# Attention rounds with the order of TensorE's work read from tables

## The edit

The scheduler `round_steps` and its constants are taken out. In its place stand three strings, `FIRST_ORDER`, `ORDER` and `LAST_ORDER`, which give the order of the steps by letter and, after a letter, the PSUM banks that the step takes. A `Plan` reads its steps off the string. The table can hold M and R steps of the following round (`later`), but `LEAD` is 0, so each round holds all of its own. The last part of `ORDER`, behind the last R (`R2`), holds 15 expert steps (F) between the S and V steps, and 8 S stand between that R and the first that needs its rows. The V weights are 17 columns wide (16 of V and one of ones) where they were 32 with zeros, and lie in two buffers, so that GpSimd writes the next round's while this round runs. `o_sum` has two buffers too.

```diff
-BIAS = {"m": 85.0, "s": 135.0, "v": 245.0, "o": 101.0, "f": 152.0, "late": -39.0}
-def round_steps(experts_at=0.0, pace=None):
...
+LEAD = 0
+ORDER = (
+    "M5M3F6M1M4M2M0M5M3M1F42FM6FM0M5FR3M1FM6FM0FM5FM3F16M0M5FGGM3FM4FM0FS5M3M2S4FFM0S5S3M4FR2GF5M3M0VS4M2M1M3S0M2M1"
...
+    "M0S5FS3M2FM1GM5GM0VS3M2M1M6S5VM0S2S4S1O3S5S6M2S0VS4M1S3M5S2S6VS0S1S4M3M5S2VS6S0F31S5S4R2VS6S0S2S5VS4S6FS0S2VV"
+    "S5FS4S6S0S2FFS5S4FS6VS0FS2S5S4VS6S0FS2S5VS4S6FS0S2VS5S4S6S0VS2S5FS4S6VS0FS2S5S4VS6FS0S2S5VS4FS6S0S2VS5S4S6S0V"
+    "S2S5S4FS6VS0FS2S5S4VS6S0FS2S5VS4S6S0S2VS1S3S5S4O6VVO0"
+)
...
 class Plan:
-    def __init__(self, experts_at=0.0, pace=None):
-        self.steps, self.bank, self.before = round_steps(experts_at, pace)
+    def __init__(self, order, lead_in, lead_out):
+        chunks = [(c, 0) for c in range(lead_in, NC)] + [(c, 1) for c in range(lead_out)]
+        streams = {
+            "M": [("M", h, t, j, later) for c, later in chunks for t in range(TPC * c, TPC * c + TPC)
+                  for j in range(c + 1) for h in range(2)],
+            "R": [("R", c, later) for c, later in chunks],
...
+        while i < len(order):
+            x = next(streams[order[i]])
+            i += 1
+            self.steps.append(x)
...
-FIRST, PLAN = Plan(experts_at=SCATTER_NS), Plan()
-LAST = Plan(pace=LAST_PACE)
+FIRST, PLAN, LAST = Plan(FIRST_ORDER, 0, LEAD), Plan(ORDER, LEAD, LEAD), Plan(LAST_ORDER, LEAD, 0)
...
-        v_op = sb("v_op", [P, NT, 2, VW])
+        v_op = [sb(f"v_op{i}", [P, NT, 2, OW]) for i in range(2)]
...
-            def v_operand(r):
-                wait(round_done, r + 1)
-                g.tensor_copy(v_op[:, :, :, 0:DH], v_all[:, :, bass.ds(r * 2 * DH, 2 * DH)]
+            def v_operand(r, par):
+                wait(round_done, r)
+                g.tensor_copy(v_op[par][:, :, :, 0:DH], v_all[:, :, bass.ds(r * 2 * DH, 2 * DH)]
...
-                                last = t.matmul(v_bank[VW * quad:VW * (quad + 1), off:], v_op[:, b, h, :],
+                                last = t.matmul(v_bank[VW * quad:VW * quad + OW, off:], v_op[par][:, b, h, :],
```

More of the change, by code:

```diff
@@ L53 @@
 H_STEPS, Y_STEPS = 2 * DB, SLAB_T * HC
[L57 to L60, removed]
-BIAS = {"m": 85.0, "s": 135.0, "v": 245.0, "o": 101.0, "f": 152.0, "late": -39.0}
-def round_steps(experts_at=0.0, pace=None):
+LEAD = 0
+FIRST_ORDER = (
+    "M0M1M2M3M4M5M6M0M1M2M3M4R5M6M0M1M2M3M4M5M6M0M1M2M3S4M5M6M0M1M4S2M3M2R5M6S0M1S4M3VS0S2S4M5M6M1M3M0M2M5S4VM6M1S4"
+    "M3M0S2S5S4S6S2M1M5S3M4VM6M0S2M1R3S5S4M2M6S0S5M1M4M3VO0S5M2M6M1S4S3VM5M0S4S3S2M6M4VM1S5M3S2M0M6S5M4M1S2VS3S5S0"
+    "M2M6S4S3M1M5S2M0M6VM4M1M3O5VM2S0S6S4S1M3M0S5R6M2M4S1M3M5S0VM6S2M1S0M4M3S2VM5M0M6S2M1M4S3S5M2M0S3S5S6VS3M1M5S4"
+    "S6M2VS0M3S1M4S5S6M2M3M0S1M4VS5S2M6M3S1M0M4VS5M6S2S3M1S0M4M5S6M2M1VM3S4S0S6M5VM2M1M4S3S0S5S6M2VS3R1M0S5S4M6M2M3"
+    "S1VM5M0M4S1M6F2O1VS3M5S0F46FM2M1FS3M5M0FM2FS1M3S5FFM0FM2S1M5M3VGF01GM2M5FS3FM4M2FFS5S6M4M3S2FFS5M4M6FS3F2M5GM4"
+    "M3M6VVM5S4F23M6FM0GM5FFS4S6M0FS5S1FM4FS0S6FM5S1M4VVGGM0M6S5F14M2FFFM0FS6M3M5FM2M0FM6S3FM5FS2S3FFFS0S2M3M6FM5F"
+    "M0FM3FS2M6R5VVM0M2F31S4FFM6S5S0FM4FS2M6S5FS0M4M6S2FS5M4FM0M6M2GM5F4O0VVGM6M3S2S5F40FFS6S1M3M2S5FS6S1FM3VM5M2M6"
+    "S1S3FFS5S1FS2M3M6O5GGVVM1S3M2S6F45FS1FM0M3S2FS6FS1M0S2FS3M6FM1M0FFM2M6M3M1VVS0FM2S6M3S1FS0FS2FM6S3M1FFM0S2M6S3"
+    "VS1FS2S0S3VS6M1S2S0S4M5VS3M6S1S2S5M0VM4M6M3M1S0S2VS5M4F06FM2FS3M1S5FFS4M3FS2M5FS1M4FR3M2M5M1M4GF3VVM2S0S5M1G"
+    "F43FM0M5FFS2S1S0FS6M5M2VS1FM0S5M2FFS6M1GM0M5VM2F61S0FM5S4FM2S0FS4M5FS0M2FS4FS5M0M2VVM4M5M0GS2FM3FM4FS2M5FM0S3F"
+    "FM4S2S5FFM3S0S2FM4S5VS3M0M2S5S1S6VS4S3M0S5M1S2VS6S4F03S1M5FM2FM6FM4S5M1M2VS6FS5M4S1M2FFS6M5M4FM1M2O6GF5VVS4M1"
+    "M0GS2F65FM4M1FFS0FM3S4M2FS1FS0M3S4FS2M1VF03GFS4M1M2FGFS6FS4S1FFR2VVS5S6S4S2FFFS1S5FS6S4VVS2S1FS5FS6S4FFFS2S1S5"
+    "VS6S4S2S1VS0S3F56S4S2VFS1S0S3S4VFS2S1S0S3FVS4S2S1S0FFFFGVS3S4S2S1GVS0S5VS3S4S2S1S6S0O5VS3F42S5S1FFS6VVS0S3S5S1"
+    "FFS6S0FFFS3FS5VVS1S6S0S3FS5FFFS1S6S0VS3FS5S1S6VVFFO0"
+)
@@ new lines @@
+ORDER = (
+    "M5M3F6M1M4M2M0M5M3M1F42FM6FM0M5FR3M1FM6FM0FM5FM3F16M0M5FGGM3FM4FM0FS5M3M2S4FFM0S5S3M4FR2GF5M3M0VS4M2M1M3S0M2M1"
+    "S5M3GM4F02M5FM1FS3M4S6FM5S3M1FFM6M4S3M5VM1S6S3M4FS5M6FS1GM3S4M5O6VS1M3S5M0VR4M6M1GF35FS0M4S2M6FS1FM0M4M2FM1S6"
+    "M0M4VS2S6M1FM0M2VM6S4M1FS0M2S6FM4S1M0FM2S6FS4M1FM0S6M2FM4FM1M0M6S2VM4S1FS2M0FM6M1S4FS2VS0S6S4M2S1VR0M6S3S5S4M2"
+    "M1M0VS6S3S5M2O4M1S0M6S3M2M5VS0M3M4S1VM6S2F50FM1S3S4FM2M6FS3FS1M4M2FM3S6FM1FM4GM2M6M3F1VM4M2M5S6VM3S4S1O2S6F54"
+    "M3M1FM6GM2VM3S1FM0S6FM2S1M3FFM6M0S1S2FFM3GM6M1VM2F03M6GFFFM5S1FS4M2FS6M1FM5M4FM2S6FM1FM5M6M4VR2S1M5S6FM4FS2M1F"
+    "M5M6S4FFM2S1M5S4FS6VS2M1S4M5VM6S2S0M3S4M1S5M2S6S0VM3S4F15M2FM6S0M3VM2S4S6M0FFS3M4FS2M6FM0S3FS4M2FGM6M0F3M2M4V"
+    "M6M0S1M2VM4F63M0M1GFS2S4FM5S0M2S1FS4FM5S0M2S1VM4S0S5M1FS2FM0M4FS5M1M2VM0M5GS4GM1VS2M6F04FS5M1FM3S6M2M1FS5FM3F"
+    "S6M2S5S1VR3O6S2M5S1M3VS6M2S1M5FS3FM6M2S1FFM5M3S1S6VVM2M1S6FS5M3M2FM1S6FS5M3FM2S6FFS1S5M3S6VS2S1S5M0S4M6VS3M2S0"
+    "M1S6S5VS4M2M3S0M1M6VS5M2M4F03S1FM6S5FM2S1S4FM5M6FS1FM2M4FFM5M1GF6O2VS4M5M0S1VM2S5M6F04M1FGFS5M2S6FFM3S5M1FS6FF"
+    "S2GM3M5M1M6VGVS2M3M5F01FFM6M3S4S2FFM5S6M4FS3M2FM5S6FS4M3M2S5VR6M4S3S5M2VS6M4S3M5S2FFM6S4S3FM2M5VM4S6M3S2FM5S6F"
+    "S4M2VS3M6FS5M4FFS2S6S3M4VS5S2M6M0M1S4S3VM5S6S2S0M4M3S1VS5M6S4S2M0M3VM1M5F64S0M2FS3FS1M0M5VS2M3M1S0FS5FM3S2M1F"
+    "M0S5FS3M2FM1GM5GM0VS3M2M1M6S5VM0S2S4S1O3S5S6M2S0VS4M1S3M5S2S6VS0S1S4M3M5S2VS6S0F31S5S4R2VS6S0S2S5VS4S6FS0S2VV"
+    "S5FS4S6S0S2FFS5S4FS6VS0FS2S5S4VS6S0FS2S5VS4S6S0FS2VS5S4S6S0VS2S5FS4S6VS0FS2S5S4VS6FS0S2S5VS4FS6S0S2VS5S4S6S0V"
+    "S2S5S4FS6VS0FS2S5S4VS6S0FS2S5VS4S6S0S2VS1S3S5S4O6VVO0"
+)
@@ new lines @@
+LAST_ORDER = (
+    "M0M1M2M3M4M5F6M0M1M2M3M4M5F06FR1FM2FM3M4FFM5FM1FGM2F34GM5M1FM2FM5FS0M1M2FS6M5S0S1FS2S6M0FM1R2S5S6FM0GM5M1M6F2"
+    "M0M5M1VM3M6GVM0M5F21FM3S6FM4S0M5FS6M3FM0S4S5M6FM3FM0S4FM5M6VF34M0M5GGS2M6FFFM0S1FS2M5FS6M1FM0M2R5O6M1S0S2M5VS0"
+    "M6M2M1FM5S0VM6M0FS2M1FS5M6S2FM0S5M1VS2M6S0M5FS1FM2M6FS0M5M1FS2FS6M0M5VVM2S1F63S4M0FS5M1M2FS4S0FM5FS1M4FS2FM0M5"
+    "S1FGM4M2VGR0M1S5M4M6VS2M0S1M3S4S5S6M0O2F3M1S4S0M5M6VS2M1S5M3S4VS0M6F21M5M3S4FM6FS5M0M3M4VS6M5M0S3FS4FM6S5M3FS0"
+    "M4FM6S5M3M0FM4M5M6VVM3GM0F42S5M6FGFM3M5FS0FFS6M3S1M0S5FFM6M3FFM1S0M5S6FM3FM1S0R6O5VS3S0M1M6FFM5M3FS1M0FM6S5VS3"
+    "S1S0S5M2M4VS6M3M1M2S0S4VM5S6M3S0F41M2S6FFM5M0M3S6VS2M5FS0M6FM3S2FM5S0FS6M2FM3GM0O5F6VS2M3M0M4VGS5M3F60S2M4FFM3"
+    "S1S4FS5FM2S3M1FS4FFM5GGM2M3M1VVM4S5F26S3M1FM0M4S5FS3FFM1S0S5M4VR3M0M1S5FFS4M3M0FS5FM1S4S3FM5M0VM1S4FS3M5FS0M4F"
+    "M1M3S5FM0M4FS1M3M5VS0FS1S4S3VM5M0S1S4S3S2VM6S1S5M4S3S2VM0M1F65FM4M3M0S2VS1M4M2S3FM0FS4M1S2M3FS0FS4M1FM2S3FGGM0"
+    "M4M1M3VM2S0M4S6VS1S3M5M2S0O4S6S1S5M3M2VS0S6S4M1S3M5VS2M0M1S6S5M4VM3S2S0M6F1M5M4M2VS3M0S6M5S4F12S3FFM0S6S4M5M3V"
+    "M0S6FS5FS4M3S6FM0FS5FGGM4M3M6M0R5VVS4M3F16S0M2S5FM4FS3M0S2M5FM4FS3M0M2S5S4VVS3FS5M4M0FS2FM3S5S4FM2FM0FS3M5FFS4"
+    "M2M0S3VS5M4M2S3VM0M5S4S3S2FFFS0S4S5VM3S2S0M4M1M6VS5S3M2S4F01M6FFM5S2S3M6M4VS5S2M6FFM3S4S5M6FM2FS3M4FM6M5GVGM2"
+    "M3M4S6VS0M5S2S3M1O4S6M5S0S2S1VS3M6S4S0M5M2VM1M6F35S4S0M2FFM1M4FS6M0S2VS1M6S4M2M0FFS1S6FS4VR2VS0S1S6S4FFFS2S0F"
+    "S1S6VVS4S2S0FS1S6FFS4FFS2S0VS1S6S4S2VS3S5S0S1VS6S4S2S3O5VS0S1S6S4VS5S2S3S0VS1S6S4S5VS2S3S0S1VS6S4S5S2VS3S0S1S6"
+    "VS4S5S2S3VS0S1S6S4VS5S2S3S0VS1S6S4S5VS2S3S0S1VVO6"
+)
@@ L71, in first, with expert_steps @@
+def expert_steps():
     def first(f):
         return [("X", f)] + [("H", f, 0, s) for s in range(H_STEPS)]
-    experts = first(0)
+    out = first(0)
     for f in range(SLABS):
-        experts += [("H", f, 1, s) for s in range(H_STEPS)]
+        out += [("H", f, 1, s) for s in range(H_STEPS)]
         if f + 1 < SLABS:
[L78 to L230, removed]
-            if x[0] == "H" and x[3] == H_STEPS - 1:
-                gates += [(("G",) + x[1:3] + (h,), pair_banks[h], end + HOP, n_s + 3 * h) for h in range(2)]
-                done[x[:3]] = float("inf")
[L234 to L237, removed]
-            continue
-        cost = {"V": 860, "O": 440, "R": 110, "X": 450}[x[0]]
-        if x[0] == "V" and x[2] >= 2 * x[1]:
-            cost = 400 if x[3] else 800
-        end = start + cost
-        mode = VW if x[0] == "V" else P
-        began, free = start, [end] * 2
-        queue = max(queue, start)
-        spent += cost
-        if x[0] == "V":
-            sums.pop(0)
-            slot_free[n_v % (P_SLOTS // GROUP)] = end + HOP
-            n_v += 1
-            if x[3]:
-                act = max(act, end + HOP) + 520
-                bank_v = act + HOP
-                o_due.append((act + HOP, ("O", x[1])))
-        elif x[0] in "RO":
-            b = take_bank(x, ("W", n_row))
-            n_row += 1
-            if x[0] == "R":
-                maxima.pop(0)
-                dve = max(dve, end + HOP) + 250
-                rows_at[x[1]] = dve + ROW_TRIP
-            else:
-                o_due.pop(0)
-                dve = max(dve, end + HOP) + 1100
-            bank_free[b] = dve + HOP
-        else:
-            experts.pop(0)
-            b = take_bank(x, ("X", x[1]))
-            act = max(act, end + HOP) + 1430
```

(141 more changed lines are left out.)

40 lines of the change are left out of this document (19 added, 21 removed).

## The computation

```python
# x: (1, 4096, 256); 16 heads of 16; 8 experts
xn = layernorm(x)
# attention, causal
q, k, v = split(xn @ in_proj.T)                 # per head
a = softmax(q @ k.T / 4 + causal_mask)          # (16, 4096, 4096), lower half
attn = (a @ v) @ out_proj.T
# mixture of experts: top 2 of 8, capacity 1280 tokens an expert
h = silu(xn_dispatched @ fc1[e].T + b1[e])      # 1024 hidden
y = h @ fc2[e] + b2[e]
ffn = layernorm(xn + gate-weighted sum of y) * gamma + beta
out = x + attn + ffn
```

## Where the time went without the edit

| what | value |
|---|---|
| median of 3 executions | 2651.39 us (2651.25 to 2653.68) |
| profiled execution: time, span | 2645.59 us, 2643.8 us |
| TensorE matmul busy | 2399.4 us, 91% |
| VectorE, ScalarE, GpSimd busy | 63%, 57%, 26% |
| mean granted TensorE clock | 0.89 of full |
| M matmuls (L1070) | x2304, mean 510 ns |
| S matmuls (L1092) | x2304, mean 492 ns |
| V matmuls (L1119) | x4608, mean 645 ns |
| expert matmuls (L1151, L1165) | x2560 each, mean 414 and 383 ns |

### Profiler output for the unedited kernel

One profiled execution on the slowest core, in us unless ns is written; L12 is line 12 of the kernel. 1 busy time (PEld: TensorE's weight loads), 2 busy tenths in 40 slices (PEclk: granted clock), 3 DMA queues, 4 the chain that ended last, 5 costly groups with the idle time before them and its releaser, 6 DMA issues. The chain is left out here.

```text
span 2643.8 us, 55901 instructions
## 1 busy us (share of the span) xinstructions
PE 2399.4 (91%) x17536; PEld 1401.0 (53%) x17536; DVE 1657.1 (63%) x3186; ACT 1500.9 (57%) x3258; POOL 682.7 (26%) x638
## 2 busy tenths in 40 slices
...
GB/s 195 234 80 40 48 19 6 19 64 47 6 2 56 43 35 3 19 64 47 7 2 52 46 35 3 19 57 53 7 2 52 46 35 4 26 24 25 110 95 159
DMA packets 104322, 124.40 MB, mean 47 GB/s; under 512 B 44818, under 2 KB 80148, under 8 KB 102500
## 3 DMA queue, kind: packets, MB, share of 16 engines
...
...
## 5 line engine op out<-in xcount | busy, mean ns | idle before, releaser
L1363 DVE TENSOR_REDUCE part<-bank 128x1 f32<-128x512 f32 (+3 forms) x2304 | 1344.3, 639 | 305.5 <-PE bank L1070 217.3
L933 ACT ACTIVATE zone<-bank 128x512 f32<-128x512 f32 (+3 forms) x2304 | 1121.6, 578 | 671.8 <-PE bank L1092 409.5
L1070 PE MATMUL bank<-k_op,q_op 48*128 48x512 f32 (+3 forms) x2304 | 962.4, 510 | 45.2 <-DMA k_op<-qk_d 16.0
L1092 PE MATMUL bank<-q_op,k_op 50*128 50x512 f32 (+3 forms) x2304 | 747.1, 492 | 42.6 <-DMA q_op<-rows 39.6
L1119 PE MATMUL bank<-zone,v_op 128*32 128x512 f32 (+3 forms) x4608 | 653.7, 645 | 49.1 <-ACT zone L933 48.9
L1070 PEld LDWEIGHTS bank<-k_op,q_op 48*128 48x128 f32 x2304 | 396.9, 195 | 346.9 <-DVE part L1363 95.9
L1092 PEld LDWEIGHTS bank<-q_op,k_op 50*128 50x128 f32 x2304 | 350.4, 209 | 314.8 <-issue 230.9
L1151 PE MATMUL bank<-slab_xt,w_sb 64*128 64x256 f32 x2560 | 418.4, 414 | 32.0 <-ACT slab_xt L963 29.6
L1165 PE MATMUL bank<-w_sb,zone 64*128 64x256 f32 x2560 | 363.2, 383 | 2.3 <-POOL zone L838 1.7
L1151 PEld LDWEIGHTS bank<-slab_xt,w_sb 64*128 64x128 f32 x2560 | 321.3, 202 | 52.4 <-issue 33.3
L836 POOL TENSOR_TENSOR tanh<-tanh,zone 128x512 f32<-128x512 f32 x160 | 204.4, 1278 | 537.7 <-ACT tanh L954 536.6
...
(10 more groups left out here) (120 smaller groups left out, 1364.4 us busy)
## 6 DMA issues: line engine op xcount, KB each, us to landing
...
```

The lines of the kernel that those rows point to most:

```text
L933: s.activation(prob[:, k % P_SLOTS, off:], bank[plan.bank[x]][:, 0:CH - off], ACT.Exp).then_inc(s_done, 1)
L1070: last = t.matmul(o[:, 0:w], q[own, i * P:(i + 1) * P], k_[own, j * CH:j * CH + w], start=True, stop=True)
L1092: last = t.matmul(o[:, 0:CH - off], k_[own, b * P:(b + 1) * P], q[own, c * CH + off:(c + 1) * CH], start=True, stop=True)
L1363: v.tensor_reduce(part[:, h, i, j:j + 1], bank[plan.bank[x]][:, 0:w], AX.X, ALU.max).then_inc(m_free, 1)
```

## A guess before measuring

TensorE was taken to bound mid-round, but to wait and run at half clock at the round's end. Pace 16, expert steps 6, wait 3.6 and beginning 5 made 31 us, six times 186: 2465 us, range 2390 to 2580.

## On the chip

Change in run time: -13.5%.

| | before | after |
|---|---|---|
| median | 2651.32 us (2648.43 to 2653.68, 4 runs) | 2292.03 us (2285.98 to 2297.56, 4 runs) |
| ratio | | 0.8645, interval 0.862 to 0.8669 |
| span of the profiled execution | 2643.8 us | 2292.3 us |
| mean granted clock | 0.89 | 0.956 |
| VectorE, ScalarE busy | 63%, 57% | 73%, 67% |

The end of a round is taken from the trace as the last `ao_sb` product of VectorE, to within 1 us. The middle rounds gave 318 us, the first 63, and the last part lost 29.

A forecast was written before the change was run, and what follows sets the result against it.

The forecast's parts named there:

- V weights: no streaming saved: Narrower V weights save no streaming, V's moving side staying 512 wide; their second buffer removes a copy no TensorE wait shows.
- The end of the round: Middle rounds, after M runs out: covering the row wait and adding 15 expert steps returns 26 us a round.
- The first round of the kernel before: Sign that mixed S and V can run at full clock: 48 exponentials in 25 us, from 450 to 475 us.
- The wait: End of a middle round: TensorE's wait for the last chunk's rows, covered by eight S, gives 3.6 us.
- Pace: End of a middle round: the last chunk's 64 S go from 49 us to 33 us, 16 us less.
- The 6 us of the expert steps: 15 expert steps at 0.414 us, 6.2 us, fill TensorE's idle time among the last S, shortening full stretches by 6 us.
- The beginning of the round: Middle rounds' start, two thin 10 us stretches at clocks 0.57 and 0.66: 5 us of the 12 lost return.
- First and last rounds, next to nothing: Outside the six middle rounds, the first and last rounds gain next to nothing.

## Afterwards

### Why the prediction had the direction right and the size too small

The forecast was 2465 us (2390 to 2580) and faster; the kernel took 2292.03 us, 0.8645 of before. The cause is the order of TensorE's steps: with the old order put back into the changed kernel it took 2668.5 us. Three quarters of what the middle rounds gained is that TensorE lost less of its clock and stood still less: time lost to the clock went from 182 to 11 us and idle time from 102 to 29 us, 243 of 318 us.

What failed is the sum. It put a middle round at 31 us, 26 at its end and 5 at its beginning, and all else at nothing; a middle round gave 53 us, 318 / 6. The end gave about 25 us, near the forecast, though from another cause; the beginning gave 14 us where 5 were counted; the rest of the round gave 10 to 14 us and the first round 63 us, both put at nothing, and the last part took 29 us back.

- **V weights: no streaming saved.** Right. Eight V matmul records take 1.05 us with 17 columns and 1.07 us with 32, both at full clock.
- **The end of the round: about right in size, wrong in cause.** The step read: 64 S and their V go at half clock because TensorE waits for the rows and has no expert steps; cover the wait, put 15 expert steps in, and 26 us a round come back (16 of pace, 6 of filled idle time, 3.6 of wait). From the first of the 64 S to the end of the round it took 55 us (1036.7 to 1091.5) and now takes 36 (886.9 to 922.8), with 6 us of expert work in it, so some 25 us. But with the expert steps moved away the clock stayed at 1.00 (2331.1 us), with a wait of 4.0 us put in it fell and came back (2322.2 us), and with both at once it came back too (2365.4 us, 13 us a round). What held the clock at 0.50 in the old order was the place of V: one S too early, so that V waited 0.26 us in each 3.34 us for ScalarE. With those V one S later, and nothing else of the old order changed, the kernel went from 2668.5 to 2567.8 us, 17 us for each middle round, and the clock behind the wait rose to 1.00 within 8 us. The first round of the kernel before, where S and V ran at full clock with mostly the same 7 S ahead, had been read as a sign that only the wait and the missing expert steps were to blame; the same loop can stay at either level. The last round of that kernel shows it too: S and V in the order of the middle rounds, and the 64 S took 34.5 us at 1.00 where they took 50 us at 0.50. The place of V decides whether a clock that has fallen comes back there, and not whether it falls.
- **The terms of the end.** The wait was mis-sized: 3.6 us is an average of 11 waits, of which the four in the first round make 32.6 of 39.6 us; in a middle round the wait for rows was 1.0 us. Pace was worth more than its 16 us: the 64 S went from 50 us to 31. The 6 us of the expert steps came out right by luck. The sum took 0.414 us, the latency of one matmul, for a step, and a step has four that overlap; 64 expert matmuls in a run took 7.07 us, 6.6 us for 15 steps, and with the steps moved away a middle round took 6.5 us more.
- **The beginning of the round: mis-sized.** The forecast counted on 5 of 12 us, from two thin stretches. With the old beginning put into the new table, 8 M and then 16 expert steps nearly in a run, the kernel took 2375.2 us, 83 us more, some 14 us for each of the six rounds. The run of expert steps fills banks that only ScalarE's tanh frees; TensorE waits 4.4 us for one, and goes on at half clock, from 976 to 992 us of the round shown.
- **First and last rounds, next to nothing: wrong both ways.** The first round ends 63 us earlier; its waits for rows alone went from 32.6 to 15.2 us. The last round's S and V end earlier too, 245 us into it where they took 278, but what follows takes 142 us where it took 80: TensorE waits 36.2 us for the `ao_sb` of VectorE, which works on the experts' outputs first and waits 3.5 to 5.3 us at a time for the DMA that gathers them. Neither round was tried by itself.
- **What was left out.** 17 us (place of V), 13 (expert steps and cover) and 14 (beginning) make 44 of the 54 us that the order alone gave a middle round, (1796 - 1471) / 6. They were measured from different orders, and need not add. The rest is open: the kernel before lost some 4 us a round in one more dip of the clock in mid-round (893 to 905 us of one), and its work was 75 us more over six rounds, which no run took apart. Why exactly the clock comes back in one place and not in another is open too.

The Trainium skill, "TensorE: Matmul & The Clock Gate", in the section "A second HAM failure mode: psum-queue depth-cycling", says of another kernel that short breaks between groups of matmuls can make the clock oscillate between its two levels. Here short breaks of 0.26 us did not make it oscillate: it stayed at the lower level (1.2 GHz) for the 44 us from 1040 to 1084 us of one round.
